# Linear attention behind a feed-forward stage: another order of the items within a step, and other places for the feed-forward items of the second half

**Profile.** The page is one execution under the profiler, slowest core; times in us unless marked ns, Lnnn a source line. Parts: engine busy times, 40 slices in busy tenths (PEclk is TensorE's granted clock), DMA queues, the critical chain, the costliest instruction groups (busy, mean ns, idle before and its releaser), DMA issues.

```text
span 275.2 us, 5610 instructions; the slowest of 8 cores (271.1 to 275.2 us)
## 1 busy us (share of the span) xinstructions
PE 232.0 (84%) x2102; PEld 161.6 (59%) x2103; DVE 213.8 (78%) x490; ACT 150.4 (55%) x348; POOL 102.8 (37%) x102
## 2 busy tenths in 40 slices
PE   1769998899896887359979699999987999899993
PEld 0423343333343663027657597877776889788992
DVE  7687789999986899998898974778885776577553
ACT  2436767788875648969946434455432342542320
POOL 6713262000011101578977776677774000100000
PEclk9999999999999999856999959999999999999999
DMA  5999900000000000000000000000000000000000
GB/s 129 241 199 234 280 6 4 1 3 1 3 1 2 2 0 1 0 0 2 0 2 0 2 2 2 2 0 2 0 2 2 2 4 0 0 2 20 0 0 21
DMA packets 9962, 8.11 MB, mean 29 GB/s; under 512 B 3600, under 2 KB 8784, under 8 KB 9936
## 3 DMA queue, kind: packets, MB, share of 16 engines
q1 hardware_dynamic: 9504, 7.74, 11.5%
q10 hardware_dynamic: 432, 0.02, 0.1%
HBM read 7.46 MB, written 0.26 MB: 28 GB/s over the span
## 4 chain that ended last, share of the span: by engine, by line
PE 50%; DVE 24%; POOL 8%; issue 7%; ACT 6%; DMA 2%; SPq 1%; ACTq 0%; DVEq 0%
PE bank L1068 45%; DVE left L972 3%; DVE left L955 2%; POOL left L529 2%; DVE fmin L938 2%; POOL left L534 2%; POOL left L541 2%; ACT right L629 2%; PE bank L1313 2%; DMA left<-in_L_attn_W_o_u 2%; DVE NM L844 1%; DVE xn L808 1%; DVE right L760 1%; DVE fmax L939 1%; ACT left L705 1%
## 5 line engine op out<-in xcount | busy, mean ns | idle before, releaser
L1068 PE MATMUL bank<-right 128*32 128x256 f32 (+3 forms) x495 | 52.2, 355 | 7.5 <-DVE NM L844 2.2
L844 DVE TENSOR_REDUCE NM<-bank 128x1 f32<-128x512 f32 x64 | 40.6, 683 | 7.0 <-PE bank L1068 7.0
L1068 PEld LDWEIGHTS bank<-right 128*32 128x32 f32 (+2 forms) x496 | 19.7, 102 | 36.5 <-DVE NM L844 10.3
L629 ACT ACTIVATE right<-bank 128x512 f32<-128x512 f32 x64 | 34.6, 593 | 7.9 <-PE bank L1068 7.7
L541 POOL TENSOR_TENSOR left<-left,frec 128x1024 f32<-128x1024 f32 x16 | 30.4, 1902 | 5.7 <-DVE frec L949 5.6
L1068 PE MATMUL bank<-right,w 128*128 128x256 f32 x128 | 30.6, 382 | 0.3 <-DVE right L1034 0.3
L723 ACT ACTIVATE right<-bank 128x256 f32<-128x256 f32 x32 | 12.2, 383 | 26.5 <-PE bank L1068 21.7
L1034 DVE TENSOR_TENSOR right<-right,bank 128x256 f32<-128x256 f32 x32 | 13.3, 421 | 15.3 <-ACT right L723 15.1
L1068 PEld LDWEIGHTS bank<-right,w 128*128 128x128 f32 x128 | 23.1, 191 | 3.2 <-DVE right L1034 0.7
L529 POOL TENSOR_TENSOR left<-fmin,right 128x512 f32<-128x512 f32 x16 | 16.7, 1043 | 21.3 <-DVE fmin L938 21.1
L1068 PE MATMUL bank<-left,right 128*32 128x128 f32 x672 | 22.0, 278 | 2.7 <-DVE left L955 2.7
(11 more groups left out here) (212 smaller groups left out, 454.6 us busy)
## 6 DMA issues: line engine op xcount, KB each, us to landing
w<-in_L_ffn_W SPq DMA_DIRECT2D x2, 1024.0 KB, 10.8
left<-in_L_attn_Wq SPq DMA_DIRECT2D x1, 512.0 KB, 5.8
left<-in_L_attn_Wk SPq DMA_DIRECT2D x1, 512.0 KB, 6.2
wv<-in_L_attn_Wv SPq DMA_DIRECT2D x1, 512.0 KB, 5.7
wo<-in_L_attn_Wo SPq DMA_DIRECT2D x8, 64.0 KB, 5.2
right<-NMT SPq DMA_DIRECT2D x32, 1.0 KB
left<-in_L_wmod SPq DMA_DIRECT2D x1, 384.0 KB, 8.1
xin<-in_L_attn_x SPq DMA_DIRECT2D x1, 256.0 KB, 3.5
```

Of the source, the lines that this page charges most:

```text
L629: nc.scalar.activation(PT[:, 2 * (q % 2):2 * (q % 2) + 2, x, :], bank[3 + p % 3][:, :].rearrange("p (c t) -> p c t", c=2), ACT.Exp, scale= ...
L844: nc.vector.tensor_reduce(NM[:, i, h:h + 1], bank[u % 3][:, :], AX.X, ALU.max, negate=True).then_inc(S["s1_red"], 1)
L1068: return nc.tensor.matmul(o, l, r, start=start, stop=stop)
```

**Old kernel.**

| | us |
|---|---|
| median of 3 runs | 277.42 (276.98 to 298.0) |
| profiled execution, own time | 277.41 |
| its span on the slowest core (core 0) | 275.2 |
| spans of the eight cores | 271.1 to 275.2 |
| busy: TensorE matmul / VectorE / ScalarE / GpSimd | 232.0 / 213.8 / 150.4 / 102.8 |

**Computes.**

```python
# first layer, second half: quantize in blocks of 16, then a linear map
scale = maximum(max(abs(xb), axis=-1) / 6.0, 1e-12)
q = GRID[searchsorted(MID, abs(xb / scale))] * sign(xb) * scale
h = silu(gate) * y
x = x + gb * fp4_linear(h, w_down)
# second layer, attention: 16 heads of 64
f = einsum('hdf,bhld->bhlf', K, t)
feats = maximum(concatenate([softmax(f), softmax(-f)], axis=-1), 1e-12)   # for q and for k
kv = cumsum(kf[:, :, :, None, :] * v[..., None], axis=2)
o = einsum('bhlf,bhldf->bhld', qf, kv)
z = einsum('bhlf,bhlf->bhl', qf, cumsum(kf, axis=2)) + 1e-12
y = (o / z[..., None]) @ Wo
```

**Patch.** The loop body of `attention1_order` is replaced by a table `STEP` of (item, lag) pairs. The items, their instructions and their number are the same; the order in which each engine meets them within a turn is another. The feed-forward items move to other places in `LATER`. The place with index 0 is the head of a turn; the place with index 2 is now behind `attend` and the place with index 1 behind `f_exp`, and `STEP` has index 2 ahead of index 1.

```diff
--- before.py
+++ after.py
@@ -134,16 +134,16 @@
 
 
 
-LATER = {0: ([], ["turn_h"] + ["quant_h"] * 2, ["down"]),
-         1: ([], ["quant_h"] * 3, ["down_add", "norm_a"] + ["quant_h"] * 2),
-         2: ([], ["scale_a", "turn_a", "ones1"], ["quant_h"] * 3 + ["turn_h"]),
-         3: ([], [], ["quant_h"] * 2 + ["down"]),
-         4: ([], [], ["quant_h"]),
-         5: ([], ["down_add", "norm_a"], ["quant_h"]),
-         6: ([], ["scale_a"], ["turn_a"]),
-         7: ([], ["turn_h"], ["down"]),
-         8: ([], ["down_add", "norm_a"], []),
-         9: (["scale_a"], ["turn_a"], [])}
+LATER = {0: (["turn_h", "quant_h"], ["down"], ["down_add"] + ["quant_h"] * 2),
+         1: (["quant_h", "norm_a"], [], []),
+         2: (["quant_h"] * 2 + ["ones1"], ["scale_a", "turn_h", "quant_h"], ["turn_a"] + ["quant_h"] * 2),
+         3: ([], [], ["quant_h"]),
+         4: (["quant_h"] * 2, ["quant_h", "down"], []),
+         5: (["down_add"], ["quant_h"], ["norm_a"]),
+         6: ([], [], ["turn_a", "scale_a"]),
+         8: ([], ["down"], ["turn_h"]),
+         9: (["down_add"], [], ["norm_a"]),
+         10: ([], [], ["turn_a", "scale_a"])}
 LATER_FIRST = dict(quant_h=2 * QUANT_STEPS + 4, turn_h=1, down=1, down_add=1, norm_a=1, scale_a=1, turn_a=1)
 
 
@@ -176,42 +176,33 @@
     return [] if n < FIRST_PROJECT else {FIRST_PROJECT: [0, 1, 2, 3], FIRST_PROJECT + 1: [4, 5]}.get(n, [k])
 
 
+STEP = [("f_shift", 0), ("turn_q", 4), ("features", 0), ("turn_k", 4), ("attend", 5), ("later", 2), ("f_sum", 1), ("divide", 5), ("divided", 5),
+        ("sum_kv", 5), ("scores", 4), ("f_exp", 0), ("later", 1), ("mask", 4), ("project_add", 0), ("project", 0)]
+
+
 def attention1_order():
 
 
     order, later = [("features", 0), ("f_raw", 0)], later_items()
-
-    def add(name, k, count=STEPS):
-        if 0 <= k < count:
-            order.append((name, k))
-
     for n in range(STEPS + LAG_ATTEND + 1):
-        k = n - LAG_ATTEND
-        at_first, after_features, at_last = later.get(n, ([], [], []))
-        order += at_first
-        add("turn_q", k)
-        add("turn_k", k)
-        if n + 1 < UNITS:
-            order += [("features", 3 * ((n + 1) // 2) + (n + 1) % 2), ("f_raw", n + 1)]
-            if n % 2 == 0:
-                order += [("features", 3 * (n // 2) + 2), ("value", n // 2)]
-        add("f_shift", n, UNITS)
-        add("f_clamp", n - 2, UNITS)
-        order += after_features
-        add("attend", k - 1)
-        for j in projects(n):
-            add("project", j)
-        add("f_exp", n, UNITS)
-        add("f_sum", n - 1, UNITS)
-        add("divide", k - 1)
-        add("sum_kv", k - 1)
-        add("divided", k - 1)
-        add("scores", k)
-        add("mask", k)
-        for j in projects(n):
-            if j % 4 == 3:
-                add("project_add", j // 4, NT)
-        order += at_last + EARLY_EXPERTS.get(n, [])
+        parts = later.get(n, ([], [], []))
+        order += parts[0]
+        for name, lag in STEP:
+            k = n - lag
+            if name == "features":
+                if n + 1 < UNITS:
+                    order += [("features", 3 * ((n + 1) // 2) + (n + 1) % 2), ("f_raw", n + 1)]
+                    if n % 2 == 0:
+                        order += [("features", 3 * (n // 2) + 2), ("value", n // 2)]
+            elif name == "later":
+                order += parts[lag]
+            elif name == "project":
+                order += [("project", j) for j in projects(n) if j < STEPS]
+            elif name == "project_add":
+                order += [("project_add", j // 4) for j in projects(n) if j % 4 == 3 and j < STEPS]
+            elif 0 <= k < STEPS:
+                order.append((name, k))
+        order += EARLY_EXPERTS.get(n, [])
     return order
```

**Effect.** Run time went down by 2.9%.

| | before | after |
|---|---|---|
| median | 277.2 us | 268.81 us (268.47 to 270.38, 4 runs) |
| ratio | | 0.9713, 95% interval 0.9664 to 0.9762 |
| profiled execution, own time | 277.41 us | 268.47 us |
| its span on the slowest core | 275.2 us (core 0) | 266.2 us (core 5) |
| spans of the eight cores | 271.1 to 275.2 us | 264.3 to 266.2 us |

The kernel became faster by 8.4 us, or 2.9%. The ratio leaves out one of the four runs before, 298.0 us, which fell in the chip's slower state. Lines of the kernel after are nine lower than before for the engines' code: L972 (reciprocal) is L963, L955 (mask) is L946, L682 (large exponential) is L673, L705 (denominator copy) is L696.

The account below looks back on a forecast made before the run. Pace set by ScalarE's exponentials and VectorE's quantization ahead of 129 us, then the loop through GpSimd, with TensorE full from 158 to 184 us. 277.4 - 3 - 1 gives about 273.4 us, range 268.5 to 278.5.

Parts of the forecast that it names:

- within 2%: Whole kernel: the outcome of a time within 2% of before, given a chance of 0.63; faster by over 2% had 0.28.
- the part from 129 to 158 us: About five turns from 129 us on, no engine full from 142: each shorter by 0.5 to 0.8 us, some 3 us.
- nothing to gain while TensorE is full: From 158 to 184 us TensorE is busy all 26 us, so the opened loop gives nothing there.
- The slower clock may stay or go; I count nothing for it: TensorE's mean clock of 0.87 from 158 to 184 us: may stay or go, counted as nothing.
- at most 1.2 us in the last steps, taken as 1 us: From 184 to 204 us TensorE is busy 18.83 of 20 us; gain at most its 1.2 us idle, taken as 1.
- the reciprocal's 5.2 us of waiting for the copy: VectorE's reciprocal waits 5.2 us in eight times for ScalarE's denominator copy; how much comes back depends on the stage.
- nothing for the stage ahead of 129 us, give or take 1.5 us: Ahead of 129 us exponentials and quantization keep the pace; waits moved by feed-forward places sum to zero, within 1.5 us.
- The strongest way to the other side: Down-projection adding and late scaling cost some 4 us, the loop brings only 2: 279.4 us; slower by over 2%: 0.09.

**Why the prediction was right about the mechanism and wrong about the size.**

The forecast was 273.4 us, 4 us less than before, and the kernel took 268.81, 8.4 us less. It was within the stated range of 268.5 to 278.5 us, close to its lower end, but the gain is twice what was forecast, and "within 2%" had been given the larger chance.

**The main cause.** The gain comes in the main from one swap in ScalarE's order: the 0.35 us copy of the denominator now stands ahead of the 1.06 us exponential, which waits for GpSimd. With this swap alone the kernel before took 269.72 us (ratio 0.9727), and with this swap alone undone the changed kernel took 277.70 us (ratio 1.0029). While the exponential stood first, each turn in which TensorE was not full had to go round from VectorE's minimum through two subtractions on GpSimd (1.04 us each), the exponential, the copy and the reciprocal (0.95 us) to the mask before the next minimum could start. From the second mask to the twelfth, ten turns took 63.1 us so and 57.8 us in the changed kernel, both at full TensorE clock, and 59.3 us with the swap alone. The Trainium skill says of this (PSUM — Partial Sum Buffer, Engine vs sequencer instructions) that the queues of ScalarE, VectorE and GpSimd are strict first-in first-out; the trace agrees, with a 0.35 us copy whose input was ready at 151.07 us held until 153.87 us, behind a wait of 2.08 us for GpSimd.

Where the time came back is read best on TensorE, between the starts of its output products of the same steps: from the second step's to the fifth's, on to the tenth's, and on to the twelfth's. Between them the trace has the same number of matmuls in both kernels (163, 410 and 153 records). Core 3 of before (start:end, length, then busy us of PE, PEld, DVE, ACT, POOL; the third number from the end is the clock):

```profile
137.49:157.20 19.71, 16.22 (x163) 12.35 (x164) 17.31 (x32) 9.95 (x19) 15.47 (x14) 1.00 0.01 2
157.20:189.17 31.97, 31.97 (x410) 25.75 (x409) 25.76 (x44) 16.50 (x28) 24.88 (x21) 1.00 0.01 2
189.17:200.60 11.43, 9.63 (x153) 8.76 (x153) 9.15 (x16) 5.36 (x9) 9.72 (x8) 1.00 0.01 1
```

and core 5 of after:

```profile
138.45:154.51 16.06, 15.50 (x163) 12.24 (x162) 14.53 (x25) 10.16 (x20) 14.88 (x12) 1.00 0.01 2
154.51:186.54 32.03, 32.03 (x410) 26.12 (x409) 28.21 (x50) 17.06 (x30) 26.58 (x23) 1.00 0.01 2
186.54:196.04 9.50, 9.50 (x153) 8.77 (x153) 8.04 (x16) 4.89 (x9) 8.09 (x7) 1.00 0.01 2
```

**Right: the part from 129 to 158 us.** About five turns, each shorter by 0.5 to 0.8 us, some 3 us in all. Measured: the first stretch is 3.65 us shorter (2.6 to 3.3 us with the swap alone), and four turns from the second mask to the sixth took 25.6 us before and 22.2 after.

**Right: nothing to gain while TensorE is full.** The forecast gave the opened loop nothing from 158 to 184 us, where TensorE was busy all the time. The middle stretch kept its length, 31.97 and 32.03 us, and took 31.97 us with the swap alone as well. The Trainium skill (Perfetto Trace Analysis, Identifying the Most-Contended Engine) warns that the busy share of matmuls is not a good measure of how close TensorE is to its limit, and names the weight loads' busy share as one of two to use instead. Here the weight loads were busy 25.75 of the 31.97 us, 81%, and no run here shows room that the matmul row hid.

**Wrong: "The slower clock may stay or go; I count nothing for it".** This was the largest missing term. Core 0, the slowest, took 66.4 us for the ten turns before, 3.3 us more than the cores that kept their clock, and cores 1, 2 and 5 took 64.7, 1.6 us more. All of it lies in the middle stretch (35.22 us on core 0). In the changed kernel no core lost anything there. A kernel that only moves the last tile's scaling by one turn held the clock there on all cores and was faster by 1.7 us (275.08 against 276.82) at the old pace of the loop. The 3.3 us are of one profiled execution, the 1.7 us of medians. The metric is the slowest of eight cores, so it pays for a fall that hits only some of them.

**Wrong in size: at most 1.2 us in the last steps, taken as 1 us.** The third stretch is 1.9 us shorter (9.98 instead of 11.43 us with the swap alone, 9.50 with the whole change). The 1.2 us was TensorE's idle time from 184 to 204 us on core 0, and that window ends inside a wait. The next products start at 204.63 us:

```profile
204.63 1.52 PE L1068 MATMUL bank<-left,right 128*32 128x128 f32 x48 [1.29 <-DVE left L955]
```

The missing 0.6 us makes it 1.8 us of idle time in these two steps, and all of it came back: TensorE was busy 9.50 of 9.50 us there after.

**Not the measure: the reciprocal's 5.2 us of waiting for the copy.** The forecast took this wait as what could come back. It did not shrink: from 129 to 204 us VectorE waited 6.1 us for the copy on core 5 of after, and 10.4 us on core 3. What shrank was the wait at the head of the loop, ScalarE's for GpSimd, from 19.2 to 2.7 us on core 3.

**Right: nothing for the stage ahead of 129 us, give or take 1.5 us.** The stretch from the start to the second mask changed from 137.5 us on core 0 of before to 137.2 on core 5 of after; as a mean of eight cores it is 1.2 us shorter. The strongest way to the other side (a slower stage here, 279.4 us) did not come.

The sum by measured terms, core 0 of before against core 5 of after: 5.6 us from the loop (3.7 and 1.9), 3.2 us in the middle stretch from the clock, 0.4 us behind the twelfth step, less 0.2 us at the start. That is the 9.0 us between the spans.

What stays open in part is the share of the other changes. The new places alone, in the old order, gave 3.9 us (273.29 us), through the clock and an earlier start of the turns. On top of the new order they gave 1.5 us (270.32 to 268.81), with intervals of the ratios that overlap; the ten turns went from 58.5 to 58.7 down to 57.8 us, and the difference lies in the first stretch (16.9 to 17.4 us, then 16.1). The rest of the new order, added to the swap, gave nothing that can be told apart in the time (269.72 against 270.32 us), though the last two steps were shorter (9.98 us with the swap alone, 9.50 with the whole order).

**What to carry to other kernels.**

In an engine's fixed order, look for a short instruction that others wait for behind a long one that itself waits for a slow engine; the price of that place is the length of the whole loop that it closes, and it is paid in every turn in which no engine is full. Read the pace from the start-to-start time of one instruction that comes once a turn, on a core whose clock is undisturbed, and compare stretches that begin and end at the same instruction of the engine that sets the limit. A window that ends at a round time can cut a wait in two: here 0.6 of 1.8 us of idle time fell behind its end. When the slowest core sets the time, look at the granted clock of every core in every stage, and count a fall as a term of the sum.

**What the runs showed of the hardware.**

The same program, with the same idle time of 2.16 us on TensorE, lost its clock on four cores of one chip and kept it on the other four: 48 products took 1.52 us at the level of 2.4 GHz (granted clock 1.00) and up to 2.79 us on cores that had fallen to 1.2 GHz (granted clock 0.50 from 158 to 160 us on cores 1, 2 and 5). On core 0 the fall made ten turns longer by 3.3 us, on cores 1, 2 and 5 by 1.6.

The length of the idle time just ahead does not decide it alone. With the last tile's scaling one turn later an idle of 1.53 us at the same place left all eight cores at the higher level. With the exponential put back in the changed kernel one core fell behind an idle of 1.50 us, and the others kept the level behind 1.68 us at that step.

A fall costs little where TensorE waits anyway. With the new places in the old order, four cores fell to the lower level between 138 and 142 us (mean clock 0.93 from 131 to 154 us). On cores 1 and 3 that turn still took 6.1 us and ten turns 62.9 us, as on the cores that kept the clock; on cores 2 and 4 ten turns took 63.2 us.
